# Four moves around the token routing of an expert layer: PE's register loads, one expert's weights, the row products, two base sums

## The chip, the cores and the metric

One Trainium2 chip, 8 cores. Each core runs the same program on its own sample (512 tokens of 512 channels); nothing passes between cores. The metric is the device time in microseconds (us) of the slowest core. Engines: PE (TensorE), DVE (VectorE), ACT (ScalarE), POOL (GpSimd) and SP, which here only issues DMAs. ACT and POOL issue DMAs too.

## What is computed

A cross attention block, a latent attention block and a mixture of experts with one shared expert, each with its residual. Only the last part matters here:

```python
shared = jnp.mean(_experts(xf, sWg, sWu, sWd), axis=1)
logits = xf @ Wgate + expert_bias
probs = jax.nn.softmax(logits, axis=-1)
topk_p, topk_i = jax.lax.top_k(probs, K)          # K = 2 of E = 8 experts
topk_p = topk_p / jnp.sum(topk_p, axis=-1, keepdims=True)
comb = jnp.sum(jax.nn.one_hot(topk_i, E) * topk_p[..., None], axis=1)
routed = jnp.einsum('ne,nec->nc', comb, _experts(xf, Wg, Wu, Wd))
return residual + shared + routed                  # then x + tanh(g_ffn) * (...)
```

`_experts` is `(silu(x Wg) * (x Wu)) Wd` with 256 inner columns.

## The kernel before

The engines run instruction lists written by hand; a semaphore wait stands in each list where it is needed. The two attention blocks fill the first 265 us. The change lies behind them.

**Shared expert and routing.** PE turns the normalised tokens y, multiplies them by the shared expert's gate and up weights (`wide`) and by the gate matrix (`logits`). DVE picks two experts per token and places each (token, expert) pair: every expert owns one slot of 128 rows, and pairs beyond 128 of an expert go to overflow slots, 15 slots in all. PE's `rows_and_shares` (16 matmuls, line 1614) turns the one-hot positions into a row list and a share for each slot; DVE writes them as `row_at` and `share` (L1175, L1177). `down(t)` (L1592) is the shared expert's last product, for four token tiles, into banks 4 to 7.

**The slot loop.** For each slot POOL gathers 128 rows of y from DRAM (`gather`, L541), PE turns them (`turn_rows`, L1623), ACT and DVE split them into two float32r parts (L777, L1187), PE multiplies by the expert's gate and up weights in two halves (`gate_up`, L1640 for slots 0 to 7), ACT and DVE form the hidden part (L784, L1194), PE turns it (L1651) and multiplies by the down weights (`s_down`, L1661). DVE scales by the share (`take_rows`, L1202), and POOL adds the 128 rows into the output in DRAM (`scatter`, L551). Scatter i waits until scatter i - 1 has landed, since two of them may touch the same row. Gather i + 2 is issued ahead of scatter i; gather 4 and with it scatter 0 wait until the base of the output, x plus the shared expert, is stored (`stored`).

**Overflow slots** take their expert's weights from an address known only at run time. PE reads seven such addresses from `over_from` into registers (`value_load`, L1692, one TENSOR_LOAD and two small instructions each) ahead of the loop, behind the wait `over_ready`.

**Expert weights.** `raws` holds all eight experts (3072 numbers a partition each, 1536 KB) over buffers that were used before: the region of expert 5 covers `prob[:, 0]`, where `silu` and `hidden` of the shared expert lie; that of 6 covers `prob[:, 1]`, from which the rows of y are stored to DRAM; that of 7 covers y in `stage`. SP issues the loads in one list (L312): expert 4 early, 0 to 3 when the last scores are done, 5 behind `down_sum`, 6 behind `y_stored`, 7 behind `base_ready`. The slots take experts in the order 4, 0, 1, 2, 3, 5, 6, 7.

**Base sums.** DVE adds tanh(g) times y to x, tile by tile, behind all of the routing (L1213, `base_ready`), then the shared expert's product (`shared_sum`, L1209, `added`), and ACT stores each tile (L810, `stored`).

Semaphores have second names: in the lists below `res_ready` is `over_ready`, `x_main` is `hot_ready` (the one-hot positions), `x_turned` is `rank_read`, `a_q_rest` is `s_rest` (the rows' second part), `wk_rest` is `s_gu_rest` (the weights' second part), `picked_in0` is the landing of gathers 0, 2, 4 and so on.

Of the kernel before, what the change touches and what calls it, by code (L numbers as in the profile page):

```python
# [71 lines left out]
def build(nc, ctx, x, ctx_in, g_xattn, g_ffn, w_k, w_q, w_v, w_p, b_proj, w_ln1, w_bq, w_latent, w_wo, w_ln2,  # L72
# [3 lines left out]
    def sb(name, shape, dt=F32):  # L76
        return ctx.enter_context(nc.sbuf_tensor(name, shape, dt))
# [5 lines left out]

    with ExitStack() as early:
        arena = early.enter_context(nc.sbuf_tensor("arena", [P, 16384], F32R))
    sb("below_spare", [P, 14336])
    spare = sb("spare", [P, 1408])[:]
    spare_b = sb("spare_b", [P, 1280], BF16)
    view = lambda at, shape: arena[:, at:at + shape[0] * shape[1] * shape[2]].rearrange(
# [42 lines left out]
        max_row = early.enter_context(nc.sbuf_tensor("max_row", [P, T], F32R))  # L132
    w2_of = sb("w2_of", [P, T])[:]
    gu_raw, d_raw = flat[0], cs.rearrange("p a t -> p (a t)")
    silu, hidden = prob[:, 0, 0:IC], prob[:, 0, IC:2 * IC]


    v_flat = v[:].rearrange("p t c -> p (t c)")
# [143 lines left out]
    def _(sp):  # L282
# [35 lines left out]
        sp.dma_start(w2_of, w2_row.partition_broadcast(P)).then_inc(w2_in, 16)  # L318
        for e in range(4):
            load_raw(e)  # L320
        sp.wait_ge(down_sum, TT)
        load_raw(5)
        sp.wait_ge(y_stored, 16)
        sp.wait_ge(gu_rest, 1)
# [497 lines left out]
    def _(dve):  # L822
# [252 lines left out]
        for t in range(TT):  # L1075
            turned_rest(oT, Y_BANK, y_main, y_rest, t)

        picks = [0]

        def pick_of(ins, by_memset=False):  # L1080
# [128 lines left out]
            nc.vector.scalar_tensor_tensor(out=x_tok[:, t], in0=banks[:, 4 + t, :], scalar=tgf[:, 1:2],  # L1209
                                           in1=x_tok[:, t], op0=ALU.mult, op1=ALU.add).then_inc(added, 1)  # L1210

        for t in range(TT):
            nc.vector.scalar_tensor_tensor(out=x_tok[:, t], in0=y[:, t], scalar=tgf[:, 1:2], in1=x_tok[:, t],  # L1213
                                           op0=ALU.mult, op1=ALU.add).then_inc(base_ready, 1)
        shared_sum(0)
        shared_sum(1)
        rest_of_rows(0)
# [17 lines left out]
    def _(pe):  # L1235
# [353 lines left out]
        def down(t):  # L1589

            for j in range(IC):
                last = pe.matmul(bank[4 + t], hidden[:, j, t * P:(t + 1) * P], d_raw[:, j * C:(j + 1) * C],  # L1592
                                 start=(j == 0), stop=(j == IC - 1))
            last.then_inc(down_sum, 1)
# [14 lines left out]
        def rows_and_shares():  # L1609

            pe.wait_ge(silu_done, 2)
            pe.wait_ge(hot_ready, SEEN + 1)
            for n in range(2 * TT):
                last = pe.matmul(bank[1][:, 0:2 * SLOTS], q_hot[:, n],
                                 spare[:, 1040 + n * 2 * SLOTS:1040 + (n + 1) * 2 * SLOTS],
                                 start=(n == 0), stop=(n == 2 * TT - 1))
            last.then_inc(rows_sum, 1)

        def turn_rows(i):

            pe.wait_ge(picked_in[i % 2], 16 * (i // 2 + 1))
            for k in range(KC):
                last = pe.transpose(bank[2 + i % 2][:, k * P:(k + 1) * P], picked[i % 2][:, k * P:(k + 1) * P], ident[:])  # L1623
            last.then_inc(s_turned, 1)
# [57 lines left out]
        pe.wait_ge(d_in, 16)  # L1682
        pe.wait_ge(logit_read, 1)
        down(0)
        down(1)
        rows_and_shares()
        pe.wait_ge(hidden_done, 2)
        down(2)
        down(3)
        turn_rows(0)  # L1690
        pe.wait_ge(over_ready, SEEN + 1)
        starts = [pe.value_load(over_from[0:1, n:n + 1], min_val=0, max_val=(E - 1) * WE) for n in range(E - 1)]  # L1692
        for i in range(SLOTS + 1):
            if i < SLOTS:
                if i < E:
                    pe.wait_ge(s_rest, SEEN + i + 1)
                else:
                    pe.wait_ge(s_main, SEEN + i + 1)
                if i == 0:
                    pe.wait_ge(rank_read, SEEN + 1)  # L1700
                elif i == 1:
                    pe.wait_ge(rows_ready, SEEN + 2)
                else:
                    pe.wait_ge(s_hidden_done, SEEN + i - 1)
                gate_up(i, 0)
            if i:
                turn_hidden(i - 1)
            if i + 1 < SLOTS:
                turn_rows(i + 1)
            if i < SLOTS:  # L1710
                gate_up(i, 1)
            if i:
                s_down(i - 1)
# [67 lines left out]
```

## Time and profile before

| | us |
|---|---|
| three runs, slowest core | 412.52, 412.92, 414.8 (median 412.92) |
| the profiled execution: its own time | 415.0 |
| its span, first to last instruction, core 4 | 413.3 |
| spans of the other cores | 408.9 to 412.0 |
| PE busy | 363.6 (88%) |
| DVE, POOL, ACT busy | 215.4, 160.2, 152.0 |
| chain that ended last: PE, DMA | 55%, 23% |
| of it the scatters into `out` | 17% |

The profile is one execution. A timeline row has its start, its length, engine, line, what was written from what, and in brackets how long the engine stood idle before it and what released it. The chain of waits is followed back from the last instruction: each piece is what the next one waited for. The granted clock is the share of full speed that PE was given.

### The profile page before, as it was taken

To read this page: it belongs to the slowest core of one execution; us is meant where nothing else is said; L and a number is where in the kernel's file an instruction comes from. 1 tells how busy PE (TensorE), PEld (TensorE's weight loads), DVE (VectorE), ACT (ScalarE), POOL (GpSimd) and SP (SyncE) were. 2 spreads that over 40 slices of the span, in tenths; PEclk is the share of its full clock that TensorE was granted. 3 is DMA by queue.
4 is the path that set the end of the run, shared out by engine and by line. 5 is a ranking of instruction groups with operands and counts; after the bars stand their busy time and mean duration, and the time that the engine had idled before them with its cause. 6 is when DMAs were issued, how large, how long until landed. Compare 5 with 4: busy or idle time off the path is not lost.

```text
span 413.3 us, 6852 instructions; the slowest of 8 cores (408.9 to 413.3 us)
## 1 busy us (share of the span) xinstructions
PE 363.6 (88%) x2793; PEld 225.2 (54%) x2793; DVE 215.4 (52%) x410; ACT 152.0 (37%) x235; POOL 160.2 (39%) x176
## 2 busy tenths in 40 slices
PE   2689999999999688999999999899938999999930
PEld 1466674343445576776555555568716776455410
DVE  1375664697733854554355555663892885211210
ACT  1446234566655114112344534254103664122100
POOL 1245760016185117217244743463030454444321
PEclk9999999999999999999999999999986999999995
DMA  7980230001100000002640000298259935555432
GB/s 140 304 286 12 76 103 2 1 2 49 56 2 0 0 2 1 2 2 73 189 149 2 2 3 0 71 326 270 75 139 317 280 56 99 102 96 85 65 47 40
DMA packets 13887, 36.38 MB, mean 88 GB/s; under 512 B 1312, under 2 KB 1312, under 8 KB 12960
## 3 DMA queue, kind: packets, MB, share of 16 engines
q1 hardware_dynamic: 8864, 25.18, 19.9%
q0 software_dynamic: 3600, 8.14, 11.2%
q10 hardware_dynamic: 1392, 2.62, 1.7%
q8 instruction: 22, 0.36, 0.4%
q14 instruction: 9, 0.07, 0.1%
HBM read 29.39 MB, written 6.55 MB: 87 GB/s over the span
## 4 chain that ended last, share of the span: by engine, by line
PE 55%; DMA 23%; DVE 6%; issue 5%; POOL 5%; ACT 3%; SPq 0%; POOLq 0%; DVEq 0%; ACTq 0%
DMA out<-sums,row_at 17%; PE banks L53 15%; PE banks L1288 11%; PE banks L1296 8%; PE banks L1383 6%; PE banks L1370 5%; PE banks L1392 4%; DMA prob<-in_W_k 3%; DMA v<-rows_of_y,row_at 3%; PE banks L1640 1%; PE banks L1300 1%; POOL arena L359 1%; ACT prob L656 1%; POOL prob L468 1%; DVE neg_max L884 1%
## 5 line engine op out<-in xcount | busy, mean ns | idle before, releaser
L884 DVE TENSOR_REDUCE neg_max<-banks 128x1 f32<-128x512 f32 (+3 forms) x128 | 69.0, 585 | 41.8 <-PE banks L1300 26.9
L656 ACT ACTIVATE prob<-banks 128x1024 f32<-128x1024 f32 (+3 forms) x64 | 54.3, 862 | 66.1 <-PE banks L1288 65.9
L1296 PE MATMUL banks<-qk 32*128 32x512 f32 (+2 forms) x384 | 60.2, 395 | 0.2
L1288 PE MATMUL banks<-qk 32*128 32x512 f32 (+2 forms) x384 | 50.4, 392 | 3.5 <-DVE neg_max L884 1.6
L1288 PEld LDWEIGHTS banks<-qk 32*128 32x128 f32 x384 | 27.7, 183 | 37.2 <-issue 20.1
L551 POOL DMA_INDIRECT out<-sums,row_at x15 | 24.8, 1656 | 46.8 <-DMA out<-sums,row_at 41.2
L53 PE MATMUL banks<-xT,arena 128*128 128x512 f32 (+1 forms) x180 | 41.2, 382 | 1.8 <-ACT v L586 1.1
L1296 PEld LDWEIGHTS banks<-qk 32*128 32x128 f32 x384 | 33.5, 183 | 6.1 <-DVE neg_max L884 3.6
L53 PEld LDWEIGHTS banks<-xT,arena 128*128 128x128 f32 x180 | 31.4, 188 | 9.2 <-ACT v L586 1.9
L1640 PE MATMUL banks<-arena 128*128 128x512 f32 x96 | 30.4, 458 | 4.3 <-DVE arena L1103 4.3
L468 POOL TENSOR_SCALAR_AFFINE_SELECT prob<-prob 128x256 f32<-128x256 f32 x32 | 14.4, 455 | 41.9 <-ACT prob L656 41.8
L541 POOL DMA_INDIRECT v<-rows_of_y,row_at x15 | 16.2, 1078 | 36.1 <-DVE share L1177 17.3
L1383 PE MATMUL banks<-prob,ones 128*32 128x512 f32 (+3 forms) x256 | 28.8, 522 | 0.9 <-POOL prob L468 0.9
L1370 PE MATMUL banks<-prob,v 128*32 128x512 f32 (+3 forms) x256 | 28.9, 524 | 0.4 <-POOL prob L468 0.4
L1661 PE MATMUL banks<-raws,v 128*128 128x512 f32 (+1 forms) x60 | 28.3, 594 | 0.6 <-ACT v L791 0.6
L1630 PE MATMUL banks<-raws,spare 128*128 x56 | 26.3, 593 | 0.0
L1392 PE MATMUL banks<-arena,oT 128*128 128x512 f32 x96 | 23.6, 398 | 2.9 <-DVE oT L929 2.9
L909 DVE RECIPROCAL o_norm<-sums 128x128 f32<-128x128 f32 (+1 forms) x18 | 21.8, 1210 | 7.4 <-ACT sums L685 7.4
L1640 PEld LDWEIGHTS banks<-arena 128*128 128x128 f32 x96 | 19.2, 208 | 10.8 <-issue 7.1
L387 POOL TENSOR_TENSOR o_norm<-sums,o_norm 128x512 f32<-128x512 f32 x6 | 7.9, 1310 | 41.2 <-DVE o_norm L909 41.2
L1194 DVE TENSOR_TENSOR o_norm<-banks,o_norm 128x256 f32<-128x256 f32 x15 | 6.4, 424 | 32.1 <-ACT o_norm L784 32.1
L1392 PEld LDWEIGHTS banks<-arena,oT 128*128 128x128 f32 x96 | 17.6, 188 | 9.9 <-DVE oT L929 3.7
(213 smaller groups left out, 631.2 us busy)
## 6 DMA issues: line engine op xcount, KB each, us to landing
raws<-in_experts SPq DMA_DIRECT2D x8, 1536.0 KB, 17.7
stage<-in_Wq SPq DMA_DIRECT2D x2, 1024.0 KB, 5.6
stage<-in_ctx SPq DMA_DIRECT2D x2, 512.0 KB, 7.0
prob<-in_W_k SPq DMA_DIRECT2D x2, 512.0 KB, 13.4
x_tok<-in_x SPq DMA_DIRECT2D x1, 1024.0 KB, 15.6
stage<-in_W_q SPq DMA_DIRECT2D x2, 512.0 KB, 19.1
v<-in_W_v SPq DMA_DIRECT2D x1, 1024.0 KB, 19.6
stage<-in_W_proj SPq DMA_DIRECT2D x1, 1024.0 KB, 19.1
```

The costliest lines, as they stand in the source:

```text
L53: last = pe.matmul(out, stationary(a, k), moving(b, k), start=(n == 0), stop=(n == 3 * len(chunks) - 1))
L551: nc.gpsimd.indirect_dma_start(out, bass.IndirectOffsetOnAxis(row_at[:, slot:slot + 1], 0), row_out[i % 2], None, compute_op=ALU.add).then ...
L656: nc.scalar.activation(prob[:, k % 2, 2 * p:2 * p + 2, q0:], banks[:, 2 * p:2 * p + 2, at:at + T - q0], ACT.Exp, scale=(D2 if causal else ...
L884: nc.vector.tensor_reduce(neg_max_of[:, h:h + 1, t], bank[at][:, 0:(t + 1) * P if causal else T], AX_X, ALU.max, negate=True).then_inc(s.m ...
L1288: return pe.matmul(to, *terms[n], start=(n == 0), stop=(n == len(terms) - 1))
L1296: return pe.matmul(to[:, 0:width], *terms[n], start=(n == 0), stop=(n == len(terms) - 1 and not causal), skip_group_check=causal)
L1370: last = pe.matmul(bank[PV_BANK][head(h), first:], v[:, k, c:c + HD], prob[:, place % 2, h, first:], start=(place == 0), stop=(place == TT ...
L1383: last = pe.matmul(bank[SUM_BANK][head(h), first:], ones[:], prob[:, place % 2, h, first:], start=(place == 0), stop=(place == TT - 1), sk ...
L1392: product = pe.matmul(bank[out_bank[t]], oT[:, a_, g, t * P:(t + 1) * P], w[:, b_, g, :], start=(g == 0 and n == 0), stop=(g == G - 1 and ...
L1630: last = pe.matmul(bank[i % 2], pT_whole[i % 2][:, k], raws[:, bass.ds(starts[i - E], WE)][:, 2 * k * I:2 * (k + 1) * I], start=(k == 0), ...
L1640: last = pe.matmul(bank[i % 2], pT[i % 2][:, a_, k], w_[:, b_, 2 * k * I:2 * (k + 1) * I], start=(k == 0 and n == 0), stop=(k == KC - 1 an ...
L1661: last = pe.matmul(bank[6 + i % 2], sT[i % 2][:, j], raw[:, GU + j * C:GU + (j + 1) * C], start=(j == 0), stop=(j == IC - 1))
```

## The change

- PE's seven register loads are spread: three behind the shared expert's products and the wait `over_ready`, ahead of `turn_rows(0)`; two behind `turn_rows(0)`; two behind `gate_up(0, 0)`.
- `rows_and_shares` goes from behind `down(1)` to behind `down(0)`.
- `silu` and `hidden` get a place of their own (`shared_parts`, in what was unused space), so the load of expert 5 waits for the end of the second attention (`b.pv_done`, `b.sum_done`) in place of `down_sum`.
- The base sums of tiles 0 and 1 go from behind the routing to ahead of it; those of tiles 2 and 3 stay.

```diff
-    sb("below_spare", [P, 14336])
+    sb("below_shared", [P, 12288])
+    shared_parts = sb("shared_parts", [P, 2, IC, T])
...
-    silu, hidden = prob[:, 0, 0:IC], prob[:, 0, IC:2 * IC]
+    silu, hidden = shared_parts[:, 0], shared_parts[:, 1]
...
         for e in range(4):
             load_raw(e)
-        sp.wait_ge(down_sum, TT)
+        sp.wait_ge(b.pv_done, G)
+        sp.wait_ge(b.sum_done, TT * G)
         load_raw(5)
         sp.wait_ge(y_stored, 16)
         sp.wait_ge(gu_rest, 1)
...
+        def base(t):
+
+            nc.vector.scalar_tensor_tensor(out=x_tok[:, t], in0=y[:, t], scalar=tgf[:, 1:2], in1=x_tok[:, t],
+                                           op0=ALU.mult, op1=ALU.add).then_inc(base_ready, 1)
+
+        base(0)
+        base(1)
         picks = [0]
...
-        for t in range(TT):
-            nc.vector.scalar_tensor_tensor(out=x_tok[:, t], in0=y[:, t], scalar=tgf[:, 1:2], in1=x_tok[:, t],
-                                           op0=ALU.mult, op1=ALU.add).then_inc(base_ready, 1)
+        for t in range(2, TT):
+            base(t)
         shared_sum(0)
...
         down(0)
+        rows_and_shares()
         down(1)
-        rows_and_shares()
         pe.wait_ge(hidden_done, 2)
         down(2)
         down(3)
+        def block_start(n):
+            return pe.value_load(over_from[0:1, n:n + 1], min_val=0, max_val=(E - 1) * WE)
+
+        pe.wait_ge(over_ready, SEEN + 1)
+        starts = [block_start(n) for n in range(3)]
         turn_rows(0)
-        pe.wait_ge(over_ready, SEEN + 1)
-        starts = [pe.value_load(over_from[0:1, n:n + 1], min_val=0, max_val=(E - 1) * WE) for n in range(E - 1)]
+        starts += [block_start(n) for n in range(3, 5)]
         for i in range(SLOTS + 1):
...
                 gate_up(i, 0)
+            if i == 0:
+                starts += [block_start(n) for n in range(5, E - 1)]
             if i:
                 turn_hidden(i - 1)
```

On PE, between the shared expert's products and the first slot, the list before (all seven register loads stand in one block, of which the first is shown):

```order
L1592 MATMUL banks<-sums,prob 128x512 [waits logit_read,d_in,hidden_done]
L1592 MATMUL banks<-sums,prob 128x512 x3
L1614 MATMUL banks<-spare,v 128x30 [waits x_main,silu_done]
L1614 MATMUL banks<-spare,v 128x30 x7
L1592 MATMUL banks<-sums,prob 128x512 [waits hidden_done]
L1592 MATMUL banks<-sums,prob 128x512 x3
L1623 MATMUL banks<-ident,v 128x128 [waits picked_in0]
L1623 MATMUL banks<-ident,v 128x128 x3
L1692 TENSOR_LOAD over_from [waits res_ready]
L1692 ISA x2
...
L1640 MATMUL banks<-arena 128x512 [waits wk_rest,x_turned,a_q_rest]
```

and the same place now (L1600 is the old L1592, L1622 the old L1614, L1631 the old L1623, L1648 the old L1640):

```order
L1600 MATMUL banks<-sums,shared_parts 128x512
L1622 MATMUL banks<-spare,v 128x30 [waits x_main,silu_done]
L1622 MATMUL banks<-spare,v 128x30 x7
L1600 MATMUL banks<-sums,shared_parts 128x512 x2
...
L1699 TENSOR_LOAD over_from [waits res_ready]
L1699 ISA x2
...
L1631 MATMUL banks<-ident,v 128x128 [waits picked_in0]
L1631 MATMUL banks<-ident,v 128x128 x3
L1699 TENSOR_LOAD over_from
...
L1648 MATMUL banks<-arena 128x512 [waits wk_rest,x_turned,a_q_rest]
```

The row products stand one token tile earlier, and the turn of the first gathered rows stands behind three of the register loads, no longer ahead of all seven.

On SP, the end of the list of loads, before:

```order
L318 DMA w_of<-in_w_row 128x512 [waits b_score_sum]
L312 DMA raws<-in_experts 128x6x512 x4
L312 DMA raws<-in_experts 128x6x512 [waits down_sum]
L312 DMA raws<-in_experts 128x6x512 [waits gu_rest,y_stored]
L312 DMA raws<-in_experts 128x6x512 [waits base_ready]
```

and now:

```order
L319 DMA w_of<-in_w_row 128x512 [waits b_score_sum]
L313 DMA raws<-in_experts 128x6x512 x4
L313 DMA raws<-in_experts 128x6x512 [waits b_sum_done,b_pv_done]
L313 DMA raws<-in_experts 128x6x512 [waits gu_rest,y_stored]
L313 DMA raws<-in_experts 128x6x512 [waits base_ready]
```

The order of the loads is the same; the wait in front of expert 5 is another, and what stood behind it in the list, expert 6, no longer stands behind `down_sum`.

## Rows read from the trace of the kernel before

**Rows 1.** The chain of waits, core 4: start, us, what (first and last scatter).
```profile
324.11 6.19 DMA out<-sums,row_at
...
405.12 1.55 POOL out L551
```
**Rows 2.** Timeline of PE, core 4, end of the routing and first slots.
```profile
296.86 1.86 PE L1614 MATMUL banks<-spare,v 128*128 128x30 f32 x16
298.56 3.68 PE L1592 MATMUL banks<-sums,prob 128*128 128x512 f32 x8
304.47 0.66 PE L1623 MATMUL banks<-ident,v 128*128 128x128 f32 x4 [2.23 <-DMA v<-rows_of_y,row_at]
309.43 2.90 PE L1640 MATMUL banks<-arena 128*128 128x512 f32 x6 [4.31 <-DVE arena L1103]
313.39 1.11 PE L1623 MATMUL banks<-ident,v 128*128 128x128 f32 x4 [1.06 <-DMA v<-rows_of_y,row_at]
314.16 4.33 PE L1640 MATMUL banks<-arena 128*128 128x512 f32 x12
...
318.90 1.64 PE L1640 MATMUL banks<-arena 128*128 128x512 f32 x6
```
**Rows 3.** Timeline of all engines, core 4: PE's weight loads ahead of the first gate product.
```profile
309.40 2.21 PEld L1640 LDWEIGHTS banks<-arena 128*128 128x128 f32 x6 [4.51 <-issue]
```
**Rows 4.** Timeline of DVE, core 4, routing to first slot.
```profile
285.88 0.19 DVE L1107 TENSOR_TENSOR sums<-banks,ebias 128x32 f32<-128x32 f32 x1 [6.10 <-PE banks L1674]
...
295.18 0.35 DVE L1166 TENSOR_TENSOR spare<-spare,pick 128x60 f32<-128x60 f32 x2
...
298.76 0.17 DVE L1173 SCALAR_TENSOR_TENSOR spare<-banks,spare 128x15 f32<-128x15 f32 x1 [1.50 <-PE banks L1614]
...
300.84 2.73 DVE L1213 SCALAR_TENSOR_TENSOR x_tok<-stage,tgf,x_tok 128x512 f32<-128x512 f32 x4
...
305.79 0.69 DVE L1187 TENSOR_TENSOR arena<-banks,arena 128x512 fp32r<-128x512 f32 x1 [0.71 <-ACT arena L777]
```
**Rows 5.** Timeline of POOL, core 4: the first two gathers.
```profile
300.02 1.32 POOL L541 DMA_INDIRECT v<-rows_of_y,row_at  x1 [17.28 <-DVE share L1177]
301.64 1.45 POOL L541 DMA_INDIRECT v<-rows_of_y,row_at  x1 [0.31 <-issue]
```
**Rows 6.** Timelines of SP and of all engines, core 4: load 3; loads 5 to 7.
```profile
265.44 6.39 SPq L312 DMA_DIRECT2D raws<-in_experts  x1
...
302.27 4.19 SPq L312 DMA_DIRECT2D raws<-in_experts  x3
```
**Rows 7.** Windows, core 4: us, busy of PE, PEld, DVE, ACT, POOL, PEclk, DMA share, GB/s.
```profile
287.00:288.00 1.00, 1.00 (x10) 1.00 (x10) 0.90 (x8) 1.00 (x1) 0.00 (x0) 1.00 0.07 29
...
306.00:307.00 1.00, 0.00 (x0) 0.00 (x0) 1.00 (x2) 0.00 (x0) 0.35 (x1) 0.90 1.04 332
317.00:318.00 1.00, 1.00 (x6) 0.83 (x5) 0.42 (x1) 0.90 (x2) 0.00 (x0) 0.98 1.05 406
330.00:331.00 1.00, 1.00 (x5) 0.74 (x4) 0.80 (x2) 0.21 (x2) 0.00 (x0) 1.00 0.21 82
```
**Rows 8.** DMA issues, core 4: the store of y's rows, KB, us to landing.
```profile
rows_of_y<-prob ACTq DMA_DIRECT2D x1, 1024.0 KB, 4.6
```
**Rows 9.** Timeline of ACT, core 4: issue of that store.
```profile
287.51 0.39 ACTq L805 DMA_DIRECT2D rows_of_y<-prob  x1
```
**Rows 10.** Timeline of POOL, core 1: first and last scatter.
```profile
324.61 1.64 POOL L551 DMA_INDIRECT out<-sums,row_at  x1 [0.27 <-issue]
...
403.60 1.55 POOL L551 DMA_INDIRECT out<-sums,row_at  x1 [3.72 <-DMA out<-sums,row_at]
```
**Rows 11.** Timelines of PE and POOL, core 3: turn of the second rows; first scatter.
```profile
309.77 0.75 PE L1623 MATMUL banks<-ident,v 128*128 128x128 f32 x4
310.27 3.33 PE L1640 MATMUL banks<-arena 128*128 128x512 f32 x12
...
319.22 2.36 POOL L551 DMA_INDIRECT out<-sums,row_at  x1 [2.72 <-DVE sums L1202]
```

## The prediction

> **What bounds the kernel now.** Read the chain of waits first, for it says what the end depends on. From 324.11 us to the end it is scatters and nothing else: 15 of them on POOL, the first at 324.11, the last issued at 405.12 [rows 1]. Each waits for the one before to land, so this is a serial train of 14 steps that takes 81.01 us, 5.8 us a step; 8.2 us behind the last issue the span of 413.3 us is over. PE is busy beside it, but nothing it does there ends last. So the end moves with two things only: **when scatter 0 goes, and how long the train takes.** Next the timelines of PE, DVE, POOL and SP between the routing and scatter 0 [rows 2 to 6]: they show what scatter 0 waits for. Last the windows, for the DMA load and PE's clock [rows 7].
>
> What the reader is to see on the way to scatter 0 (core 4): the row products run at 296.86 for 1.86 us, DVE makes the row list at 298.76 [rows 2, 4], POOL issues gather 0 at 300.02 and gather 1 at 301.64 [rows 5]. PE ends the shared products at 302.24, stands 2.23 us for gather 0, turns its rows at 304.47, and starts the first gate product only at 309.43 [rows 2]. ACT and DVE have split those rows at 306.48 [rows 4]. The weight loads of that product show 4.51 us of idle put down to "issue" [rows 3], which is waiting for nothing that the profile shows: that is the block of seven register loads, from the end of the turn (305.13) to 309.43, 4.30 us, **0.61 us each**. Then PE waits again, 1.06 us for gather 1, and turns its rows at 313.39. That gather took 11.75 us from its issue where gather 0 took 4.45; in between SP issued loads 5, 6 and 7 at 302.27 [rows 6]. Turn 1 to scatter 0 is 10.72 us.
>
> **The change part by part.** Row products: one token tile of `down` is half of the products behind them (3.68 us for eight matmuls), about 1.75 us. But the wait in front of them is for the one-hot positions, which DVE ends at 295.53 [rows 4]; so they start at about 295.55 in place of 296.86, a gain of 1.3 us. DVE is then free for the row list at 297.45, since what lies between (one hidden product, one weight split) was done 1.50 us before the old result came at 298.76 [rows 4]. Gather 0 goes at 298.7 and lands at 303.15 if it takes its 4.45 us. The shared products end a little later, at 302.5, because PE stands 0.3 us for the positions.
>
> Register loads: three of them, 1.84 us, stand between 302.5 and the turn, so the turn comes at 304.4, practically where it was (304.47). The earlier gather buys nothing by itself: its waiting time is now filled with the loads, which would be PE's next late thing. If the gather landed at 304.4 or sooner, the loads are hidden. The next two loads (1.23 us) lie beside the split of the rows (304.47 to 306.48, 2.01 us), so the first gate product starts at 306.4 in place of 309.43: **3.0 us.** The last two lie bare behind it, 1.2 us. The product itself is 2.90 us at half the clock, 1.64 us at full [rows 2]. Turn 1 follows at 310.5 or 309.3, in place of 313.39, if gather 1 has landed by then.
>
> PE's clock is the unknown here. In this stretch the granted clock falls from 1.00 to 0.50 (2.4 to 1.2 GHz) at about 306.9, after PE had done only one 0.66 us turn since 302.24, and is back at about 317 [rows 7]. With the change PE stands still for shorter pieces (302.5 to 304.4, 305.1 to 306.4, then 1.2 us); whether the clock still falls no row of before decides. From turn 1 to scatter 0 core 4 needs 10.72 us with twelve gate matmuls at 4.33 us; core 3, with its clock back sooner, needs 9.45 with the same twelve at 3.33 [rows 2, 11]. At full clock scatter 0 comes at 309.3 + 9.45 = 318.75, at half at 310.5 + 10.72 = 321.2. I take the middle, 320.0, since the gaps shrink but do not vanish: **4.1 us earlier.**
>
> Load 5: it goes to the tail of loads 0 to 3. SP is in the issue of load 3 from 265.44 to 271.83 [rows 6], then free, so load 5 queues there and nothing else of SP is late. The engines are done with loads 0 to 3 at 287 (0.07 busy in the window behind it) and move about 0.33 MB a us when full [rows 7]; 1.5 MB more is 5 us, to about 292. In its way is the store of y's rows, issued at 287.51, 4.6 us to landing [rows 8, 9]: it lands between 292.1 (untouched) and 297.1 (behind all of load 5). Both are before 298.7, when gather 0 wants it, so this costs nothing on the path; the margin is 1.6 us. Load 6, next in SP's list, then goes at 292 to 297 in place of behind load 5 at 302.27, and load 7 behind the last base sum.
>
> Base sums: two of the four (2.73 us together, [rows 4]) move into DVE's idle 6.10 us before the logits and are free there. The other two end at 300.9 (the 1.3 us from above, two sums fewer) in place of 303.57; DVE next waits for turn 0 anyway, so the gain is only that load 7 goes 2.7 us sooner. The own place of `silu` and `hidden` costs nothing: same instructions, other address.
>
> The train: on core 4 the engines are busy until 330 (0.21 in the window at 330) [rows 7], and the first scatter takes 6.19 us [rows 1]. On core 1 scatter 0 went when its loads and stores were done, and its 14 steps took 403.60 - 324.61 = 78.99 us [rows 10]. With loads 5 and 6 (3 MB, 10 us of full engines) gone from behind 302, the engines should be quiet by about 320, as scatter 0 goes. I take core 1's train: **2.0 us.** Bounds: 0 (the early steps are slow for another reason) and about 2.5.
>
> Sum against the profiled execution: 4.1 + 2.0 = 6.1 off the span of 413.3, to 407.2; core 1 by the same steps ends at 320.0 + 79.0 + 8.2 = 407.2 too. The profiled execution itself took 415.0, 2.1 above the median 412.92; from the median the sum gives 406.8, and I say **407.0**.
>
> **A rule against the row.** The row first: gather 1 took 11.75 us, 256 KB beside 4.6 MB of loads, so a gather that meets loads can come 7 us late. The Trainium skill's page "DMA: Bandwidth & Descriptors" (Queues, rings and completion order) says that each engine takes turns between queue rows, a packet at a time. By that rule a gather meeting one load would lose about as much time as its own data needs (an estimate), some 1 us: gather 0 would land near 304.1, still hidden, and the sum would be the same with the two late-gather rivals struck out. The row of gather 1 doesn't bear that out, so both rivals keep a chance.
>
> **The rivals.** *Train unchanged.* The early steps are slow because gathers run between scatters, not because of loads: only the 4.1 us remain, 408.8. For it: gathers go on through most of the train. Against: core 1.
>
> *Gather 1 still late.* It goes at 300.3, load 7 at about 301; if it takes 11.75 us again it lands at 312.0, turn 1 gains 1.4 us, scatter 0 goes at 322.7. With a train of 79 to 81 that is 409.5 to 411.5. Against: one load in the way, not three.
>
> *Slower: gather 0 caught behind load 6.* Load 6 now goes as soon as y's rows are stored, and the later load 5 lets that happen, the nearer it lies to gather 0. If gather 0 takes 11.75 us, it lands at 310.4; the first gate product starts at 312.4, at half clock turn 1 comes at 316.5, scatter 0 at 327.2, and with the old train of 81.0 the median becomes 416.0. It decides from a gather 0 of about 8.6 us, at which scatter 0 is back at 324.1. Against: only what is left of load 6 is in its way, and load 7 can't be, since it waits for the base sums.
>
> *No effect.* Something else sets scatter 0: on core 1 it goes 0.27 us behind POOL's own work before it [rows 10], so there POOL came last, which waits for the stores of the output's base: 411 to 413. Against: those stores moved beside the same loads.
>
> **How the numbers follow.** Forecast 407.0: 0.70, by itself 404 to 409.5 (full clock and train: 5.4 + 2.5 off, with a little for register loads that start while the last matmuls still run; half clock: 2.9 + 1.0 off). Train unchanged 0.10; gather 1 late 0.10, half of it below the bound; gather 0 caught 0.05; no effect 0.05. A measurement of this kernel tells about 0.5% (2.1 us) from no change. Faster: 0.70 + 0.10 + 0.05 = 0.85; same 0.10; slower 0.05. The range takes in forecast, unchanged train and the better half of the late gather: 403.5 to 410.8.
>
> **What would show it.** Right: row products at about 295.6, turn 0 within 0.5 us of 304.4, the first gate product 2 us behind it without 4 us of "issue", turn 1 at 309 to 310.5, loads 5 and 6 moving before 302 and the engines quiet by 320, scatter 0 at 319 to 321, 14 steps in 79 us. Wrong: idle time of PE ahead of a turn put down to a gather, a first scatter of over 6 us on most cores, or a chain that no longer ends in scatters.

## The result and the profile after

The changed kernel takes 411.07 us, the median of 20 runs (the kernel before, timed in turn with it: 415.78, also of 20). The ratio is 0.9903, 95% interval 0.9882 to 0.9925: **faster by 1.0%, some 4.0 us; the forecast was 407.0, some 5.9 us off 412.92, and the range ended at 410.8.** Executions (and, in the means below, cores) that were disturbed by a lower clock on one half of the chip are in the two medians, which they lift by some 0.7 us, and left out of everything else. The profiled execution took 410.47 us; its span is 408.7 on core 6, and the other cores lie between 401.8 and 407.6.

So two numbers are off. Of the 4.1 us between 407.0 and 411.07, 2.2 are level (0.9903 times 412.92 is 408.9: two of the three runs from which the forecast started are the lowest of the twenty) and 1.9 are gain that did not come. The rest is about those 1.9.

The chain of waits of the slowest core, core 6, from the routing to the end (start, us, what):

```profile
297.84 1.32 POOL v L543
299.46 9.95 DMA v<-rows_of_y,row_at
309.45 1.12 PE banks L1631 x4
310.57 5.04 PE banks L1648 x12
...
321.23 5.57 DMA out<-sums,row_at
327.59 4.91 DMA out<-sums,row_at
...
395.03 4.79 DMA out<-sums,row_at
400.58 1.55 POOL out L553
```

The end of the kernel is the same train of scatters as in [rows 1], and what lies ahead of it is named at once: gather 1, 9.95 us from its issue to the turn of its rows, and then twelve gate products that take 5 us. The train itself runs from 321.23 to 400.58: 79.35 us for 14 steps, and 8.1 us more end the span.

The timeline of PE on core 6 over the same stretch, which answers to [rows 2]:

```profile
294.60 1.94 PE L1622 MATMUL banks<-spare,v 128*128 128x30 f32 x16 [0.36 <-DVE spare L1175]
296.38 5.40 PE L1600 MATMUL banks<-sums,shared_parts 128*128 128x512 f32 x12
303.72 0.66 PE L1631 MATMUL banks<-ident,v 128*128 128x128 f32 x4 [1.94 <-DMA v<-rows_of_y,row_at]
305.79 2.93 PE L1648 MATMUL banks<-arena 128*128 128x512 f32 x6 [1.41 <-DVE arena L1196]
309.45 1.12 PE L1631 MATMUL banks<-ident,v 128*128 128x128 f32 x4 [0.74 <-DMA v<-rows_of_y,row_at]
310.22 5.39 PE L1648 MATMUL banks<-arena 128*128 128x512 f32 x12
```

The row products wait 0.36 us for the one-hot positions, as forecast, and the first gate product stands 2.07 us behind the turn, with no time put down to "issue": the block of [rows 3] is gone. But turn 0 and turn 1 each wait for a gather, and both gate products run at half speed (2.93 us where a core at full clock needs 1.65).

The windows of core 6 (us, busy of PE, PEld, DVE, ACT, POOL, the granted clock, DMA share, GB/s) answer to [rows 7]:

```profile
296.00:302.00 6.00, 5.78 (x17) 2.56 (x16) 4.99 (x12) 0.00 (x0) 2.77 (x2) 1.00 0.86 299
302.00:306.00 4.00, 0.87 (x5) 0.63 (x6) 0.96 (x2) 0.60 (x1) 0.95 (x1) 0.89 0.76 173
306.00:307.00 1.00, 1.00 (x3) 0.81 (x4) 1.00 (x2) 0.00 (x0) 0.00 (x0) 0.50 1.04 285
...
314.00:315.00 1.00, 1.00 (x3) 0.77 (x3) 0.48 (x2) 1.00 (x2) 0.00 (x0) 0.50 0.02 8
316.00:317.00 1.00, 1.00 (x7) 0.86 (x6) 0.96 (x2) 0.85 (x2) 0.00 (x0) 1.00 0.00 0
```

The loads are over by 314 (DMA share 0.02), where before the engines were full at 317 and down to 0.21 only at 330 [rows 7]: that is what the train gained. The clock falls from 1.00 to 0.50 (2.4 to 1.2 GHz) behind PE's idle stretch, 0.87 us busy of four, and is back at 316, nearly as late as on core 4 before.

Core 2 of the same execution went the other way. Its PE timeline:

```profile
302.23 0.66 PE L1631 MATMUL banks<-ident,v 128*128 128x128 f32 x4 [1.39 <-DMA v<-rows_of_y,row_at]
304.30 1.65 PE L1648 MATMUL banks<-arena 128*128 128x512 f32 x6 [1.41 <-DVE arena L1196]
307.55 0.66 PE L1631 MATMUL banks<-ident,v 128*128 128x128 f32 x4 [1.59 <-DMA v<-rows_of_y,row_at]
307.96 3.33 PE L1648 MATMUL banks<-arena 128*128 128x512 f32 x12
```

and its window of the us in which core 6 has lost the clock (columns as above):

```profile
306.00:307.00 1.00, 0.00 (x0) 0.00 (x0) 1.00 (x2) 0.00 (x0) 0.00 (x0) 1.00 1.03 377
```

Here the clock stayed at 1.00 although PE did nothing from 306 to 307, and the faster product only brought PE sooner to a gather that was not there yet (1.59 us). Of the eight cores three kept the clock (0, 2, 7) and five did not; the three then waited 0.84 to 1.64 us for gather 1. Of the five, four had it back some 3 us later, and only core 6 ran at 0.50 for ten.

The stretches of every core, from the timelines of PE and POOL, as means over the cores of each profiled execution (the last column runs from the first product of `down`, so that it holds the move of the row products too):

| us | gather 0 issued to turn 0 | turn 0 to first gate product | that to turn 1 | turn 1 to scatter 0 | train, 14 steps | first product of `down` to end |
|---|---|---|---|---|---|---|
| before | 4.17 | 5.00 | 2.95 | 10.41 | 81.37 | 118.6 |
| after | 5.46 | 2.07 | 2.96 | 10.01 | 79.37 | 113.4 |

The columns hide one thing. From turn 0 to scatter 0 seven of the eight cores take 14.66 to 14.74 us, whether they kept the clock or lost it, waited for gather 1 or not; core 6 takes 17.51. ACT's timeline shows what holds the seven: it splits the rows of slot 0, issues the four stores of the output's base, and only then splits the rows of slot 1. On core 0:

```profile
302.70 0.60 ACT L779 ACTIVATE arena<-banks 128x512 fp32r<-128x512 f32 x1 [9.05 <-PE banks L1631]
302.71 5.27 ACTq L812 DMA_DIRECT2D out<-x_tok  x4
308.03 0.60 ACT L779 ACTIVATE arena<-banks 128x512 fp32r<-128x512 f32 x1 [4.73 <-DVE x_tok L1218]
```

and on core 6:

```profile
304.41 0.60 ACT L779 ACTIVATE arena<-banks 128x512 fp32r<-128x512 f32 x1 [9.79 <-PE banks L1631]
...
310.61 0.60 ACT L779 ACTIVATE arena<-banks 128x512 fp32r<-128x512 f32 x1 [5.60 <-PE banks L1631]
```

The second split stands 5.32 to 5.39 us behind the first on the seven, since the last store waits for DVE's last shared sum (L1218), and scatter 0 follows it by 8.64 to 8.67 us; a sooner turn 1 doesn't move it. On core 6 turn 1 came too late for that (6.20 us between the splits), and at half clock scatter 0 followed by 10.62. Why the clock stayed down on this core alone is open.

### The profile page after: what moved, and what is told of

It reads as the page before. It is cut to its first block, busy times and chain, and to the rows that moved or that the text cites. A ratio compares the mean times of both kernels' runs of the same rounds, so it can differ in the third digit from the quotient of the medians.

```text
span 408.7 us, 6853 instructions; the slowest of 8 cores (401.8 to 408.7 us)
## 1 busy us (share of the span) xinstructions
PE 363.4 (89%) x2793; PEld 225.4 (55%) x2793; DVE 217.0 (53%) x410; ACT 152.2 (37%) x235; POOL 161.3 (39%) x176
## 4 chain that ended last, share of the span: by engine, by line
PE 54%; DMA 22%; DVE 8%; issue 6%; POOL 6%; ACT 3%; SPq 0%; POOLq 0%; DVEq 0%; ACTq 0%
DMA out<-sums,row_at 17%; PE banks L53 14%; PE banks L1296 11%; PE banks L1304 8%; PE banks L1391 6%; PE banks L1378 5%; PE banks L1400 4%; DMA prob<-in_W_k 3%; DMA v<-rows_of_y,row_at 2%; PE banks L1648 2%; PE banks L1308 1%; POOL arena L361 1%; DVE neg_max L886 1%; ACT prob L658 1%; POOL prob L470 1%
## 5 line engine op out<-in xcount | busy, mean ns | idle before, releaser
L1648 PE MATMUL banks<-arena 128*128 128x512 f32 x96 | 31.4, 471 | 1.4 <-DVE arena L1196 1.4
L1648 PEld LDWEIGHTS banks<-arena 128*128 128x128 f32 x96 | 19.8, 215 | 8.2 <-issue 2.9
```

Of the source, the lines that this page charges most:

```text
L1648: last = pe.matmul(bank[i % 2], pT[i % 2][:, a_, k], w_[:, b_, 2 * k * I:2 * (k + 1) * I], start=(k == 0 and n == 0), stop=(k == KC - 1 an ...
```

## The experiments

The question is where the 1.9 us stay: in the spread of the cores (the slowest of eight has late gathers and half clock again), or in a part of the change that gives less than its price in the sum. Each expectation states its own two theories, A and B. Single spans of one kernel differ by 2 us from core to core, so the kernels are compared by the mean span of their cores over all executions, with a 95% interval, and by the mean of the slowest core; the kernel before has 410.08 +- 0.35 (slowest 413.2), 409.97 +- 0.26 (413.1) and 409.52 +- 0.30 (412.3) beside the three sets below, the changed one 405.49 +- 0.37 (408.8). The changed kernel was timed apart from these sets, among which the kernel before differs by 0.6, so a difference of that size between a variant and the change says little.

**One part undone at a time.** The loads of expert 5 and 6 wait as before:

```diff
-        sp.wait_ge(b.pv_done, G)
-        sp.wait_ge(b.sum_done, TT * G)
+        sp.wait_ge(down_sum, TT)
         load_raw(5)
```

> The change with one part undone: load 5 waits for down_sum again (silu and hidden keep their own place). Theory A (each part works as forecast; what is missing comes from the slowest core): gather 0 lands 4.1 us after its issue again instead of 5.4, turn 0 up to 1 us sooner, but gather 1 is late by about 10 us and the train of 14 steps is back at 81 to 82 us averaged over the cores instead of 79.4; ratio to before 0.995 to 0.998. Rival B (load 5 takes as much by its collisions with the gathers as it gives to the train): ratio as with the whole change, 0.989 to 0.992.

The ratio to before is 0.9989 (0.9961 to 1.0018): with three parts of four in place, nothing is gained. That is nearest to theory A, but the late gather 1 of A did not come: no core waits for it. The mean core has 409.79 +- 0.41, 4.3 us over the full change. The stretches say why. Gather 0 to turn 0 takes 3.79 us and gate product to turn 1 1.56, both shorter than in any kernel so far, but turn 1 to scatter 0 takes 14.27, the first step of the train 9.89 and the train 83.29. The chain of waits on core 3 of this kernel names it:

```profile
304.39 1.33 DVE x_tok L1217 x2
305.72 0.02 issue
305.74 11.53 DMA out<-x_tok
317.28 0.26 issue
317.54 0.94 POOL v L542
318.48 0.27 issue
318.75 9.07 DMA out<-sums,row_at
```

Scatter 0 no longer waits for PE: it waits for the stores of the output's base, 11.53 us amid loads 5, 6 and 7, and the first scatter is then caught by the rest of them. What PE gains ahead of this point is lost in that wait: with load 5 behind 302, the stores and the train are held by loads whatever PE does.

The register loads in one block behind turn 0:

```diff
-        starts = [block_start(n) for n in range(3)]
         turn_rows(0)
-        starts += [block_start(n) for n in range(3, 5)]
+        starts = [block_start(n) for n in range(E - 1)]
...
-            if i == 0:
-                starts += [block_start(n) for n in range(5, E - 1)]
```

> The change with one part undone: all seven register loads in one block behind turn 0. Theory A: first gate product 5.0 us behind turn 0 again instead of 2.1, clock at half on all cores until some 10 us later, scatter 0 3 to 4 us later; ratio 0.997 to 1.000. Rival B (with gather 1 late, PE would wait for it anyway and the loads hide in that wait): scatter 0 less than 1.5 us later, ratio 0.991 to 0.994.

Ratio 0.9947 (0.9904 to 0.9990), mean core 408.85 +- 0.44: 3.4 us over the full change. Scatter 0 comes 3.3 us later behind the row products, as theory A had it; the ratio lies between the two theories. Turn 0 to the first gate product takes 5.66 us in the mean, and the timelines of PE and of its weight loads on core 0 show the block again (the second row is the weight load, the third the product):

```profile
302.38 0.63 PE L1631 MATMUL banks<-ident,v 128*128 128x128 f32 x4 [1.28 <-DMA v<-rows_of_y,row_at]
308.87 2.21 PEld L1648 LDWEIGHTS banks<-arena 128*128 128x128 f32 x6 [6.10 <-issue]
308.90 2.90 PE L1648 MATMUL banks<-arena 128*128 128x512 f32 x6 [5.89 <-issue]
```

The idle time before the weight load is 6.10 us here, where core 4 of the kernel before had 4.51 [rows 3]. The spreading of the register loads does what the sum said, and a little more.

The row products behind `down(1)` again:

```diff
         down(0)
+        down(1)
         rows_and_shares()
-        down(1)
```

> The change with one part undone: row products behind down(1) again. Theory A: gather 0 is issued 1.4 us later, and since turn 0 waited for that gather on all cores, turn 0 and scatter 0 come about 1 us later (the gather then has less of load 6 in its way); ratio 0.992 to 0.994. Rival B (the gather is bound by load 6 and lands when that is done, whenever it is issued): turn 0 unmoved, ratio 0.989 to 0.991.

Ratio 0.9895 (0.9849 to 0.9941), mean core 406.49 +- 0.52: 1.0 us over the full change, by an interval of about 0.6, where the forecast had 1.3. But the ratio shows no loss, as theory B had it, and turn 0 hardly moves: 11.18 us behind the first product of `down`, 10.94 in the change, because gather 0, issued later, takes 4.58 us in place of 5.46. Behind it five of the six cores wait for gather 1 (0.89 to 3.51 us). What the earlier row products are worth beside the loads is not settled.

All four base sums behind the routing again:

```diff
-        base(0)
-        base(1)
...
-        for t in range(2, TT):
+        for t in range(TT):
             base(t)
```

> The change with one part undone: all four base sums behind the routing. Theory A: load 7 is issued 1.4 us later, everything else unmoved but for the end of load 7 nearer to gather 2; scatter 0 within 0.5 us; ratio 0.989 to 0.992. Rival B (load 7 later keeps gather 1 free, or the later end of load 7 catches gathers 2 and 3): ratio outside of that, by 0.002 or more.

Ratio 0.9849 (0.9787 to 0.9911), mean core 405.33 +- 0.33: by the mean core no difference from the full change. The ratio, from three executions, lies under theory A's range, with the 0.9903 of the change inside its interval. The stretches move against each other: the first gate product to turn 1 takes 1.98 us (2.96 with the two sums ahead), turn 1 to scatter 0 10.90 (10.01). Load 7 goes behind the last base sum, so later sums leave gather 1 more room; but ACT's second split still stands 5.32 or 5.33 us behind its first on all eight cores, held by the stores of the base, so the sooner turn 1 buys nothing. PE's timeline on core 0 of this kernel shows one more thing:

```profile
304.28 1.66 PE L1646 MATMUL banks<-arena 128*128 128x512 f32 x6 [1.41 <-DVE arena L1194]
305.78 0.60 PE L1629 MATMUL banks<-ident,v 128*128 128x128 f32 x4
```

Two register loads stand between this product and the turn, and the turn starts with no gap behind it: where the gather is there, they cost nothing.

The load of expert 5 alone, in the kernel before (with `silu` and `hidden` at their new place):

```diff
-        sp.wait_ge(down_sum, TT)
+        sp.wait_ge(b.pv_done, G)
+        sp.wait_ge(b.sum_done, TT * G)
         load_raw(5)
```

> The kernel before with the earlier load 5 alone (and the own place of silu and hidden). Theory A (the parts need each other: with the loads out of the way the seven register loads are what scatter 0 waits for, and with the register loads spread the loads are): the train is at 79.5, but scatter 0 comes no sooner because first gate product and clock are as before; mean core span 1 to 2 us under before, ratio 0.995 to 0.998. Rival B (load 5 is worth its undoing, 4.3 us, by itself): 0.988 to 0.991.

Ratio 0.9967 (0.9941 to 0.9993), mean core 407.97 +- 0.31 against 409.52: 1.6 us, as theory A had it. Its train takes 79.06 us, as short as that of the full change: **the train's 2 us are the work of this one wait.** So by undoing, the parts are worth 4.3 + 3.4 + 1.0 - 0.2 = 8.5 us, the whole 4.6 (410.1 to 405.5): they need one another. Without load 5's move the stores of the base set scatter 0, and PE's gain ahead of it is worth 0.3 us, not told from nothing; without PE's gain, load 5's move shortens the train alone.

**What holds the rest: clock or gathers?** Loads 6 and 7 held back until turn 1 is done, so that both gathers run free:

```diff
         sp.wait_ge(y_stored, 16)
         sp.wait_ge(gu_rest, 1)
+        sp.wait_ge(s_turned, SEEN + 2)
```

> The change with loads 6 and 7 held until the rows of gather 1 have been turned. Theory A (gathers 0 and 1 are late because loads 6 and 7 move then): gather 0 lands 4.0 to 4.5 us after its issue instead of 5.4, gather 1 is not waited for, turn 0 comes 1 us and turn 1 1 to 2 us sooner; but the loads move at 308 to 318 and meet gathers 2 and 3 and the stores of the base, so the first train steps are long again; ratio 0.988 to 0.994. Rival B (the gathers are slow on their own account, because they follow the positions sooner): turn 0 still 5.4 us behind the issue of gather 0.

The gathers are free: 3.90 us to turn 0 and 1.71 to turn 1, in place of 5.46 and 2.96. The kernel gains nothing by it: ratio 0.9907 (0.9871 to 0.9943), mean core 406.07 +- 0.38, 0.6 over the change. PE's timeline on core 7:

```profile
302.19 0.60 PE L1632 MATMUL banks<-ident,v 128*128 128x128 f32 x4
304.21 1.66 PE L1649 MATMUL banks<-arena 128*128 128x512 f32 x6 [1.41 <-DVE arena L1197]
305.91 0.65 PE L1632 MATMUL banks<-ident,v 128*128 128x128 f32 x4
```

and the chain of waits of the same core:

```profile
307.77 10.67 DMA out<-x_tok
318.45 0.26 issue
318.71 0.95 POOL v L544
319.65 0.27 issue
319.92 5.51 DMA out<-sums,row_at
```

Turn 0 follows the shared products without a wait, and the clock stays up; the 3 MB now meet the stores of the base instead (10.67 us), and turn 1 to scatter 0 takes 12.87. The loads' collision was moved, not removed.

Products of PE that nobody reads, to fill its idle time and hold the clock:

```diff
+        def idle_products(count):
+
+            to = bank[3].rearrange("p (a c) -> p a c", a=4)
+            for _ in range(count):
+                pe.matmul(to, ones_row[:], ones_row[:].unsqueeze(1).broadcast_to([P, 4, P]), start=True, stop=True)
...
+        idle_products(5)
         turn_rows(0)
         starts += [block_start(n) for n in range(3, 5)]
+        idle_products(5)
...
             if i == 0:
                 starts += [block_start(n) for n in range(5, E - 1)]
+                idle_products(3)
```

> The change with 13 products of constants on PE, written to a bank that the next turn overwrites: five ahead of turn 0, five between turn 0 and the first gate product, three behind that product. They compute nothing that is used. Theory A (the cores that end last are those whose clock fell to half in these gaps): the granted clock stays at 1.00 from 300 to 320 on all cores, the twelve gate matmuls of the first two slots take 3.3 us everywhere, scatter 0 of the slowest core comes 1 to 2 us sooner; ratio to before 0.986 to 0.988. Rival B (the slowest core is set by late gathers, or the products stand in the way of the turns): clock held but ratio 0.990 or more.

Ratio 0.9850 (0.9814 to 0.9885). The mean core, 405.15 +- 0.37, is not surely under the change's 405.49; the slowest has 407.2 for 408.8, from three executions only, and the spread of the cores is 1.5 us for 2.0. The mean granted clock rises from 0.978 to 0.983. But the kernel with all base sums behind the routing, which has no idle products, shows the same from as many executions: ratio 0.9849, slowest core 407.6, spread 1.6. So that the clock did it is not shown.

Both together (the wait of SP and the thirteen products, as in the two diffs above):

> Both together: the products of constants of the run keep (nothing that is used) and loads 6 and 7 held as in hold67. Theory A: the two gains lie at different waits and add, as far as the later loads don't lengthen the train: ratio 0.984 to 0.990. Rival B (one wait hides the other): no better than the better of the two.

Ratio 0.9905 (0.9881 to 0.9928), mean core 407.07 +- 0.49: 1.6 us worse than the change. That is theory B. Now the idle products ahead of turn 0 stand in the way of a gather that has already landed (4.94 us to turn 0, no wait for a DMA), and the stores of the base still meet the loads (11.74 us to scatter 0).

**Giving the gather room by an earlier store.** The store of y's rows goes ahead of ACT's other work, so that load 6 may go sooner and be out of gather 0's way:

```diff
+        act.wait_ge(yw_ready, SEEN + TT)
+        act.dma_start(rows_of_y[0:T].rearrange("(t p) c -> p t c", p=P), y_norm).then_inc(y_stored, 16)
...
-        act.wait_ge(yw_ready, SEEN + TT)
-        act.dma_start(rows_of_y[0:T].rearrange("(t p) c -> p t c", p=P), y_norm).then_inc(y_stored, 16)
```

> The change with the store of y's rows issued ahead of the logits' copy on ACT, about 3.5 us sooner. Theory A (gathers 0 and 1 are late because load 6 moves late, and it moves late because it waits for that store, which shares the engines with load 5): the store lands about 3 us sooner, load 6 is done before gather 0 needs the engines, gather 0 takes 3.8 to 4.3 us instead of 5.5, turn 0 and scatter 0 come about 1 us sooner, the train stays at 79.4; mean core span 1 to 1.5 us under that of the change, ratio to before 0.985 to 0.988. Rival B (the store then shares the engines with loads 0 to 3 and lands as late as now, or load 7 alone is enough to make the gathers late): no difference to the change, 0.989 to 0.991.

Ratio 0.9915 (0.9878 to 0.9951), mean core 405.42 +- 0.33: nothing, as theory B had it. The store is issued 3.8 us sooner in the mean, but it takes 10.3 us to land in place of 7.2, so load 6 goes only 0.7 us sooner. Gather 0 is free on half of the cores (about 4 us to turn 0) and takes 4.9 to 6.0 on the others.

The same with all four base sums ahead of the routing, by which load 7 goes right behind load 6:

```diff
-        base(0)
-        base(1)
+        for t in range(TT):
+            base(t)
...
-        for t in range(2, TT):
-            base(t)
```

> As store, with all four base sums ahead of the routing, so that load 7 goes right behind load 6. Theory A (a gather is late by what moves beside it): loads 6 and 7 together move until about 301, gather 0 is late again (5 to 6 us), but gather 1, gather 2 and the base's stores have free engines; front no better than in the change, scatter 0 to the end 0.3 us shorter; ratio 0.985 to 0.990. Rival B (only the stores of the base and the train count): better than store.

Mean core 406.85 +- 0.57 (there is no ratio for it): 1.4 us worse. PE's timeline on core 4:

```profile
295.14 5.40 PE L1598 MATMUL banks<-sums,shared_parts 128*128 128x512 f32 x12
303.23 0.66 PE L1629 MATMUL banks<-ident,v 128*128 128x128 f32 x4 [2.70 <-DMA v<-rows_of_y,row_at]
305.30 2.93 PE L1646 MATMUL banks<-arena 128*128 128x512 f32 x6 [1.41 <-DVE arena L1196]
```

With two loads beside it gather 0 takes 6.63 us to turn 0 here and 7.74 on core 5.

The earlier store with eight idle products in the places of the thirteen (2, 4 and 2 for 5, 5 and 3):

> As store, with eight products of constants in PE's gaps (two, four and two; nothing that is used). Theory A: clock at 1.00 through the first slots on nearly all cores, so that the late cores lose 1 to 2 us; mean core span 0.3 to 0.6 us under store, ratio 0.982 to 0.986. Rival B (the clock is not what sets the slowest core): as store.

Ratio 0.9897 (0.9847 to 0.9947), mean core 404.83 +- 0.49 and slowest 408.2: not told apart from the change, although the first gate product runs at full clock on all eight cores of its profile (1.63 to 1.66 us).

**The idle products a second time,** the thirteen of above, with all base sums behind the routing:

```diff
-        base(0)
-        base(1)
...
+        idle_products(5)
         turn_rows(0)
...
```

> The change with thirteen idle products of PE ahead of the first gate product and behind it (their results are not used), and with all four base sums behind the routing again. It asks for the second time whether the clock, held over the gap, brings the slowest core forward, and whether the base sums ahead of the routing are worth anything. Theory A (what is left of the miss is the clock that falls on some of eight cores and not on others, and the base sums are worth nothing): the mean span of the cores is 405.0 to 405.6, as with the idle products alone (405.15), the slowest core has about 407.3, 1.5 under that of the change (408.8), the spread of the cores is about 1.5 against 2.0; ratio to the kernel before 0.983 to 0.988. Theory B (the smaller spread with the idle products came by chance, from three executions): the slowest core has 408.5 to 409.2 and the spread is 2.0; ratio 0.988 to 0.992.

Only two executions can be compared, 407.07 and 407.54 us, 0.984 of the kernel before without an interval; mean core 403.57 +- 0.50 beside 409.41 +- 0.38 for the kernel before, slowest 405.6. That is 1.4 us under the range that A gave for the mean core, and 2.9 under B's for the slowest: the slowest core is sooner again, but the level is lower than either theory has it, so neither is borne out. Between this kernel and the one with idle products alone (405.15) lie 1.6 us, and as programs only the base sums' place parts them, which by itself gave 0.2. PE's timeline on core 6 (L1700 are the idle products):

```profile
296.10 5.40 PE L1598 MATMUL banks<-sums,shared_parts 128*128 128x512 f32 x12
300.94 1.73 PE L1700 MATMUL banks<-ones_row 128*128 128x512 f32 x5
302.50 0.60 PE L1629 MATMUL banks<-ident,v 128*128 128x128 f32 x4
302.86 1.41 PE L1700 MATMUL banks<-ones_row 128*128 128x512 f32 x5
304.52 1.65 PE L1646 MATMUL banks<-arena 128*128 128x512 f32 x6 [0.25 <-DVE arena L1194]
...
306.70 0.60 PE L1629 MATMUL banks<-ident,v 128*128 128x128 f32 x4
```

Here the first gate product takes 1.63 to 1.67 us on all eight cores: the clock held everywhere, turn 1 finds its gather landed, and turn 0 to scatter 0 takes 14.6 to 14.7 us on all of them: none is like core 6 of the change. The kernel is the fastest of the study. How much of its lead is the clock is open: from the row products to the end its profiled execution takes 110.8 us in the mean where the change takes 111.2, and it came to the row products at 292.5 in place of 294.0. The idle products stand behind that place, and the kernel with the base sums alone moved back came to it at 294.8.

## Why the prediction missed

**Right, with sizes.** Row products: 2.24 us behind the first product of `down` where it was 3.44, so 1.2 for the 1.3 forecast. First gate product: 2.07 us behind turn 0 where it was 5.00, so 2.9 for 3.0. Train: 79.37 for 81.37, the 2.0 that the prediction took from core 1 [rows 10], and the run with load 5 alone shows the cause. The reading was loose, though: on core 1 the loads were not done when scatter 0 went at 324.61, for load 7, issued at 303.5, took 23.9 us to land. Base sums: nothing, as said.

**Failed: "from the median the sum gives 406.8" (the level).** The sum stood on the profiled execution's 415.0 and was then moved down by 2.1 to the median of three runs. None of the seventeen later runs of the kernel before is under 413.79, so 415.0 was its usual time and the step down was the error. It is behind the 2.2 us of level and has nothing to do with the mechanism.

**Failed: "I take the middle, 320.0".** From turn 0 to scatter 0 the forecast had 15.6 us (304.4 to 320.0), between 14.35 at full clock and 16.8 at half. Seven cores take 14.66 to 14.74, near the first end but held there by ACT's stores, which the sum did not have; core 6 takes 17.51, beyond the other end, and the metric is the slowest. Step by step on core 6, from the row products at 294.60 (0.95 us sooner than forecast): turn 0 0.3 us later by the forecast's own steps, the first gate product 0.1, turn 1 0.2, and turn 1 to scatter 0 11.78 us where the middle was 10.1 and the "half clock" end 10.72: 1.7 us, with the clock at 0.50 until 315. Scatter 0 goes at 321.23 in place of 320.0, and with a train 0.35 longer than the 79.0 the span is 408.7 in place of 407.2.

The sum was made on the slowest core of one execution, which stood 1.6 us over the mean from gather 0 to scatter 0 (24.1 against 22.5), and credited the change with that bad luck. It came back on another core, 2.9 over the mean. By the mean core the forecast's end was close: 113.8 us from the first product of `down` to the end (293.42 to 407.2), and 113.4 came; but the mean before was 118.6 there and not core 4's 119.9. Over all executions the mean core gained 4.0 to 4.6 us, by the set of the kernel before, and the slowest, by the ratio, 4.0, where 6.1 was forecast: the spread stayed.

What makes the spread is not settled. On core 6 it was the clock, with a late gather 1. With idle products the slowest core has 407.2 and 405.6 in two kernels with few executions, but 408.2 and 409.2 in the two others, and 407.6 came without any. A part lies ahead of the change: the cores of its profiled execution come to the first product of `down` between 289.5 and 293.6.

**Failed: "this costs nothing on the path" (load 5).** Load 5 itself is out of the way, but load 6, which it releases, is not, and load 7 goes behind that: DMA share 0.86 from 296 to 302 on core 6. Gather 0 takes 5.46 us to turn 0, 1.3 over the 4.17 of before and 1.6 over the 3.90 with loads 6 and 7 held back. This ate all that the earlier row products had won. The rival in which gather 0 is caught behind load 6 had the mechanism right; it came at a fifth of its price, 1.3 us for 7.3 (11.75 - 4.45). Its "load 7 can't be" is wrong: load 7 was issued 2.3 us behind gather 0 on all eight cores, ahead of the landing. By the rule of the Trainium skill's page "DMA: Bandwidth & Descriptors" (Queues, rings and completion order), engines taking turns between queue rows, the loss beside one load was estimated at some 1 us. The trace agrees in kind: 1.6 us beside the end of load 6 and the start of load 7, and 2.8 to 3.9 where load 7 ran beside it from the start (6.63 and 7.74 against 3.79 to 3.90 free).

**Right in place, wrong in reason: turn 0.** It was to stand where it was because three register loads "stand between 302.5 and the turn" and fill the wait. It stands where it was (10.9 us behind the first product of `down` in the mean, 10.8 before), but all eight cores wait there for gather 0, 0.71 to 2.27 us, and none for "issue". The register loads of core 6 (their number, least, median and longest in ns, first and last start) say why:

```profile
L1699 PEldq TENSOR_LOAD <-over_from x7: 301/310/492, 298.8 to 306.5; - x7
```

The first three start at 298.8, 299.7 and 300.3, while PE's shared products run until 301.78, so they cost PE nothing; free gathers give 3.79 us from gather to turn with the same three loads in the list. Two errors cancel, 1.84 us of loads that are not on the path and 1.3 us of gather that are: that turn 0 came where it was forecast is luck. For the same reason the last two, which were to "lie bare behind it, 1.2 us", cost nothing where the gather is in time.

**The rivals.** "Gather 1 still late" came true by a part, on the three cores that kept the clock (0.84 to 1.64 us) and on two others (0.28 and 0.74); but only on core 6 did that move scatter 0 by more than 0.1 us, since ACT's second split holds the others. "No effect" named the stores of the base as what scatter 0 waits for; the run without load 5's move shows that wait at full size, so it was load 5, not the rest, that struck it out. "Train unchanged" fell with the train.

## What to carry to other kernels

When the metric is the slowest of several cores, make the sum on the mean core and then ask what spread stays; removing the bad luck of the core that was slowest is a gain only if it is removed on all of them. A load moved out of one stretch sets free the next in its list: follow the whole list to where the last one now lands, and name what it meets there. Before giving a price to a sooner step, ask what else the next one waits for: here turn 1 came sooner or later without moving scatter 0, because another engine's list held the second slot. Parts of a change that share a releaser are not additive: here the losses of undoing them one at a time sum to 8.5 us and the whole gives 4.6.

## What the hardware showed unasked

- The granted clock falls on some cores and not on others after nearly the same idle time: in the changed kernel core 2 waited 1.39 us for gather 0 and kept 1.00, core 3 waited 1.46 and ran the first gate product in 2.60 us; with the earlier store a core that waited 1.51 kept it and one that waited 1.20 did not. Where it fell in the changed kernel, it was back after some 3 us on four cores and after ten on the fifth.
- Seven register loads in one block, the same instructions, stand behind 4.51 us of idle weight loads on core 4 of the kernel before [rows 3] and 6.10 us on core 0 of the kernel with the block put back. There two of the seven TENSOR_LOADs took 1.07 and 1.10 us, on core 4 before none more than 0.49. What slowed them was not tried.
